# Making the one-hots of two message-sum loops on GpSimd instead of VectorE, in an eight-layer graph network kernel

## The chip, the cores and the metric

The kernel runs on one core of a Trainium2 chip. Times are device microseconds (us) of that core for one execution of the whole program; a kernel's time is the median of its runs.

The core has five engines with a program each, which wait for one another only by semaphores. PE (TensorE) multiplies matrices, DVE (VectorE) and ACT (ScalarE) work on rows, POOL (GpSimd) is a programmable vector engine and also issues the indirect DMAs, and SP (SyncE) issues the plain ones.

## The reference, cut to what matters

The program is a residual network of eight layers over a graph with 625 nodes (256 features each) and 20,000 edges that are sorted by destination. Four graph layers alternate with four feed-forward layers. What matters here are the sums over edges of the attention graph layer ("layer 1") and of the last graph layer ("layer 3"):

```
# layer 1: eight heads of 32, one weight per edge and head
out[n] = sum over edges e with dst[e] = n of  w[e, head] * h[type[e], src[e]]      / sum of w
# layer 3: two heads of 128
out[n] = sum over edges e with dst[e] = n of  alpha[e, head] * (v[src[e]] + e_proj[e])   / sum of alpha
```

The weights are a softmax over the edges of one destination. All of it is in 32-bit floats.

## The kernel before, in words

The edges are kept in T = 162 tiles of 128 edges (a multiple of U = 6), each of which belongs to one of W = 5 windows of P = 125 destination nodes. A sum over edges is one matrix product for each tile: a one-hot matrix (128 edges x 125 nodes, 1 where the edge's destination is the node) is the stationary operand, the tile's messages (128 x 265 in layer 1, 128 x 258 in layer 3) are the moving operand, and the product is added in PSUM to the sums of the tile's window. In the trace such a product is two weight loads and two matmuls, since the operands are 32-bit.

The one-hot of a tile is one instruction, `onehot_of` (line 794): an iota row of 125 is compared with the tile's column of local destinations. It goes into one of three slots of `oh`.

The loops over tiles are written by `tiles` (line 369 is its hardware loop): the first six tiles stand by themselves, then a loop runs 26 times with six tiles in its body. Each engine has its own copy of the loop. On PE, `window_of` reads the windows of the next six tiles from SBUF into a register once in each pass through the body (line 813), and takes three bits of it for each tile; `add_up` (line 819) is the product, and it raises the semaphore `l1m_product` or `l3m_product`.

Layer 1's message loop: SP loads rows of `he_tab` into six slots of `hx` (line 1329). DVE waits until the product three tiles back is done, makes the one-hot (line 794), waits for the row and multiplies it by the eight weights into one of three slots of `msg1` (line 1475, raising `l1m_messages`). ACT waits for the same product and appends nine columns of weights (line 1422, `l1m_weights`). PE waits for both semaphores (lines 1379 and 1380), computes the window's address and multiplies.

Layer 3's message loop: SP loads rows of `ve_tab` into six slots of `ve` (line 1803). DVE waits for the product three tiles back, copies the two weights (line 1933), makes the one-hot (line 794) and weighs the second half of the row (line 1936, raising the semaphore called `l3m_onehots`). ACT weighs the first half (line 1888, `l3m_messages`). PE waits for both and multiplies.

POOL's program is straight, without loops. It issues the gathers of a layer's first pass over the tiles (line 779, 162 indirect DMAs for each loop) and has nothing to do in the two message loops. In layers 1 and 3 the first pass computes the scores, with one-hots of its own from line 794 in the same three slots, which PE turns (line 1362 in layer 1, line 1831 in layer 3); then come the maxima over edges, and then the message loop.

Of the kernel before, what the change touches and what calls it, by code (L numbers as in the profile page):

```python
# [15 lines left out]
P, W = 125, 5  # L16
EP = 128
U = 6
T = (E + W * (EP - 1)) // EP
# [135 lines left out]
def build(nc, d, places, widths):  # L155
# [4 lines left out]
    with ctx:  # L160
# [5 lines left out]
        def sem(name):  # L166
            if name not in sems:
                sems[name] = ctx.enter_context(nc.semaphore(name))
            return sems[name]
# [8 lines left out]
        iota = sb("iota", [128, T])  # L178
# [202 lines left out]
        def wait_over(eng, name, value):  # L381

            if not isinstance(value, int) or value > 0:
                eng.wait_ge(sem(name), value)
# [385 lines left out]
        def gathers(pool, loop, idx, table, buf, free, keep=False):  # L770


            for t in range(T):
                i, b = divmod(t, U)
                if t >= U:
                    pool.wait_ge(sem(free), t - U + 1)
                    if keep:
                        pool.wait_ge(sem(f"stored{b}"), stored(loop, i))
                pool.indirect_dma_start(buf[:, b, :], None, table,  # L779
                                        bass.IndirectOffsetOnAxis(ap=idx[:, t:t + 1], axis=0)).then_inc(sem(f"gathered{b}"), 16)  # L780
# [11 lines left out]
        def onehot_of(dve, t, slot):  # L792

            return dve.tensor_scalar(oh[:, slot, :], iota[:, 0:P], field(t, DLOC), None, ALU.is_equal)  # L794
# [22 lines left out]
        def add_up(pe, loop, w, onehot, part, n):  # L817

            pe.matmul(PSUM[0:P, ds(w, n)], onehot, part, start=False, stop=False).then_inc(sem(loop + "_product"), 1)  # L819
# [512 lines left out]
        def l1_pool(pool):  # L1332
            pool.wait_ge(sem("indices_ready"), 1)
            for k in range(2):
                pool.wait_ge(sem(f"h_written{k}"), 16 * NR)
            gathers(pool, "l1s", idx_hs, h_tab, hx, "l1s_kept", True)

        def l1_tensor(pe):
            wait_blob(pe, 2)
            wn, wtv, at = G1.w("Wn", r=NR, k=2), G1.w("WT", r=NR, k=2), G1.w("attn", k=2)  # L1340
            for r in range(NR):
                wait_bank(pe, "l1_v", r)
                for f in range(2):
                    for k in range(2):
                        ins = pe.matmul(bank("l1_v", r)[:, 16 * f:16 * f + 16], wn[:, r, k, 128 * f:128 * f + 128],
                                        at[:, k, :], start=k == 0, stop=k == 1)
                full(ins)
            wait_empty(pe, "l1_v")
            xnt_tensor(pe, 2)
            wait_empty(pe, "xnt2")  # L1350
            nodes(pe, "l1_s", XNT, vt, 128)
            for r in range(NR):
                nodes(pe, f"l1_h{r}", XNT, wtv[:, r], C)
            wait_empty(pe, f"l1_h{NR - 1}")

            def scores(i, b):
                w = window_of(pe, i, b, 1)
                if tile := tile_at(i, b):
                    _, t, s = tile
                    pe.wait_ge(sem("l1s_onehots"), t + 1)  # L1360
                    wait_over(pe, "l1s_copied", t - 1)
                    pe.transpose(PS[s % 2][0:P, 0:128], oh[:, s % 3, :], ident[:, :]).then_inc(sem("l1s_turned"), 1)
                if tile := tile_at(i, b, 1):
                    i1, t, s = tile
                    pe.wait_ge(sem("l1s_copied"), t + 1)
                    wait_over(pe, "l1s_picked", t - 1)
                    pe.matmul(PS[2 + s % 2][:, 0:NR * NH], ohT1[:, s % 2, :], s16_any[:, ds(pe.scalar_reg_alu(ALU.logical_shift_right, w, 2), NR * NH)],  # L1367
                              start=True, stop=True).then_inc(sem("l1s_product"), 1)
            tiles(pe, scores, 3)
            edge_max_tensor(pe, 0, NH, mv1, sc1)  # L1370
            wait_empty(pe, "amax0")
            open_sums(pe, 265)
            pe.wait_ge(sem("weights1_ready"), 1)

            def body(i, b):
                w = window_of(pe, i, b, 1)
                if tile := tile_at(i, b, 1):
                    _, t, s = tile
                    pe.wait_ge(sem("l1m_messages"), t + 1)
                    pe.wait_ge(sem("l1m_weights"), t + 1)  # L1380
                    add_up(pe, "l1m", w, oh[:, s % 3, :], msg1[:, s % 3, :], C + 9)
            tiles(pe, body, 1)
            close_sums(pe, "l1m", 265)

# [42 lines left out]
        def l1_vector(dve):  # L1427
# [40 lines left out]
            def body(i, b):  # L1468
                if tile := tile_at(i, b):
                    i0, t, s = tile  # L1470
                    wait_over(dve, "l1m_product", t - 2)
                    onehot_of(dve, t, s % 3)
                    dve.wait_ge(sem(f"rows_loaded{s}"), (i0 + 1) * 16)
                    w8 = wt9[:, ds(t, 1), 0:8].rearrange("p a h -> p (a h)")
                    dve.tensor_tensor(msg1[:, s % 3, 0:C].rearrange("p (h d) -> p h d", h=NH),  # L1475
                                      hx[:, s, 0:C].rearrange("p (h d) -> p h d", h=NH),
                                      w8.unsqueeze(2).broadcast_to((128, NH, HD)), ALU.mult).then_inc(sem("l1m_messages"), 1)
# [299 lines left out]
        def l3_sync(sp):  # L1777
            wait_empty(sp, "l3_v")
            for lo, hi in NODE_PARTS:
                sp.dma_start(kv_tab.rearrange("(p w) c -> p (w c)", w=W)[lo:hi], kvb[lo:hi].rearrange("p w c -> p (w c)"))\  # L1780
                    .then_inc(sem("kv_written"), 16)

            def body(i, b):
                if tile := tile_at(i, b):
                    _, t, s = tile
                    wait_over(sp, "l3_turned", t - U + 1)
                    sp.dma_start(ea[:, s, 0:128], turn_tab[ds(t, 1), :, :].rearrange("a p c -> p (a c)"))\
                        .then_inc(sem(f"features_back{s}"), 16)
                    sp.dma_start(ea[:, s, 128:256], msg_tab[ds(t, 1), :, :].rearrange("a p c -> p (a c)")).then_inc(sem(f"features_back{s}"), 16)
                if tile := tile_at(i, b, 5):  # L1790
                    _, t, s = tile
                    sp.wait_ge(sem("l3_values"), t + 1)
                    sp.dma_start(ve_tab[ds(t, 1), :, :].rearrange("a p c -> p (a c)"), ve[:, s, :])\
                        .then_inc(sem(f"stored{s}"), 16)
            tiles(sp, body, 5)
            for b in range(U):
                sp.wait_ge(sem(f"stored{b}"), stored("l3", T // U))

            def load(i, b):
                i, t, s = tile_at(i, b)  # L1800
                wait_over(sp, "l3m_messages", t - U + 1)
                wait_over(sp, "l3m_onehots", t - U + 1)
                sp.dma_start(ve[:, s, :], ve_tab[ds(t, 1), :, :].rearrange("a p c -> p (a c)")).then_inc(sem(f"values_loaded{s}"), 16)
            tiles(sp, load)

        def l3_pool(pool):
            pool.wait_ge(sem("kv_written"), 32)
            gathers(pool, "l3", idx_src, kv_tab, kvg, "l3_scored")

        def l3_tensor(pe):  # L1810
            wait_blob(pe, 6)
# [34 lines left out]
            def sums(i, b):  # L1846
                w = window_of(pe, i, b, 1)
                if tile := tile_at(i, b, 1):
                    _, t, s = tile
                    pe.wait_ge(sem("l3m_messages"), t + 1)  # L1850
                    pe.wait_ge(sem("l3m_onehots"), t + 1)
                    add_up(pe, "l3m", w, oh[:, s % 3, :], msg3[:, s % 3, :], C + 2)
            tiles(pe, sums, 1)
# [39 lines left out]
        def l3_vector(dve):  # L1893
# [35 lines left out]
            def sums(i, b):  # L1929
                if tile := tile_at(i, b):  # L1930
                    i0, t, s = tile
                    wait_over(dve, "l3m_product", t - 2)
                    dve.tensor_copy(msg3[:, s % 3, C:C + 2], sc3[:, ds(t, 1), :].rearrange("p a h -> p (a h)"))
                    onehot_of(dve, t, s % 3)
                    dve.wait_ge(sem(f"values_loaded{s}"), (i0 + 1) * 16)
                    dve.tensor_scalar(msg3[:, s % 3, 128:256], ve[:, s, 128:256], sc3[:, ds(t, 1), 1], None, ALU.mult)\
                        .then_inc(sem("l3m_onehots"), 1)
            tiles(dve, sums)
            dve.wait_ge(sem("l3m_taken"), W)
            wait_empty(dve, "l3_skip")  # L1940
# [110 lines left out]
```

## Time and profile before

| what | value |
|---|---|
| time before, median of 3 runs | 2376.77 us (2374.12 to 2379.84) |
| the profiled execution: its own time | 2380.72 us |
| the profiled execution: its span | 2378.9 us |
| mean granted clock of PE | 0.905 of full speed |
| PE busy | 1884.6 us (79% of the span) |
| DVE busy | 1266.1 us (53%) |
| ACT busy | 757.7 us (32%) |
| POOL busy | 774.0 us (33%) |
| layer 1's message loop | 1068 to 1190 us in the span |
| layer 3's message loop | 2159 to 2283 us in the span |

"Busy" is the time in which an engine had an instruction at work. PE's weight loads stand apart as PEld, and the small instructions of an engine's sequencer (registers, branches, waits) as PEldq, DVEq and so on. The span is what the profiler recorded; the execution's own time is 1.8 us longer. The two loops together are some 246 us, a tenth of the program.

### The profile page before, as it was taken

How to read it: one execution, taken by the hardware profiler on the slowest of the kernel's cores; microseconds unless marked ns; L12 is line 12 of the kernel's file. 1: busy time of each engine (PE TensorE's matmuls, PEld its weight loads, DVE VectorE, ACT ScalarE, POOL GpSimd, SP SyncE). 2: the span in 40 equal slices, each digit the busy share in tenths (PEclk: the TensorE clock that was granted, in tenths of full speed). 3: DMA queues.
4: the chain of work that ended last, by engine and by line, in shares of the span. 5: the costliest groups of instructions: out<-in, count | busy, mean ns of one | idle time of the engine just before them, and what ended most of it. 6: DMA issues, size and time to landing. Idle time of an engine off the chain costs nothing.

```text
span 2378.9 us, 42021 instructions
## 1 busy us (share of the span) xinstructions
PE 1884.6 (79%) x7179; PEld 1229.5 (52%) x7180; DVE 1266.1 (53%) x4768; ACT 757.7 (32%) x2472; POOL 774.0 (33%) x821
## 2 busy tenths in 40 slices
PE   4676666667799877738866888798998999996779
PEld 3233333334578655524445222477887777773357
DVE  7875555553212155467743777301112777777853
ACT  4002222222243333322232777412002334434541
POOL 0037777773000277710001777200000555540000
PEclk9999999999798855559977999998999999998989
DMA  4026666665101577725520555600003999984610
GB/s 167 0 70 171 170 169 171 168 171 184 71 1 43 152 210 208 202 60 175 168 93 27 156 156 156 216 1 33 1 1 116 282 283 290 288 267 126 177 55 12
DMA packets 240224, 324.80 MB, mean 137 GB/s; under 512 B 35115, under 2 KB 201899, under 8 KB 237351
## 3 DMA queue, kind: packets, MB, share of 16 engines
q0 software_dynamic: 46656, 144.21, 23.4%
q1 hardware_dynamic: 193508, 179.85, 23.3%
q8 instruction: 30, 0.49, 0.1%
q14 instruction: 30, 0.25, 0.0%
HBM read 251.74 MB, written 72.19 MB: 136 GB/s over the span
## 4 chain that ended last, share of the span: by engine, by line
PE 41%; DMA 21%; issue 12%; DVE 10%; POOL 8%; ACT 5%; DVEq 1%; SPq 1%; ACTq 0%; POOLq 0%
PE PSUM L754 13%; DMA arena_gnn<-xn_tab,arena_gnn 11%; PE PSUM L732 10%; PE PSUM L819 6%; POOL arena_gnn L779 5%; DMA arena_gnn<-h_tab,idx_hs 4%; DMA arena_gnn<-msg_tab 4%; POOL arena_gnn L864 3%; PE PSUM L1837 3%; DVE arena_gnn L1475 2%; PE PSUM L1838 1%; PE PSUM L703 1%; ACT arena_gnn L1888 1%; DVE arena_ffn L583 1%; PE PSUM L757 1%
## 5 line engine op out<-in xcount | busy, mean ns | idle before, releaser
L819 PE MATMUL PSUM<-arena_gnn,oh 128*125 128x265 f32 (+2 forms) x972 | 375.2, 506 | 82.7 <-DVE arena_gnn L1475 22.7
L819 PEld LDWEIGHTS PSUM<-arena_gnn,oh 128*125 128x125 f32 x972 | 145.8, 189 | 312.0 <-issue 311.5
L779 POOL DMA_INDIRECT arena_gnn<-kv_tab,idx_src x162 | 153.1, 945 | 473.1 <-DMA kv_tab<-arena_gnn 333.5
L794 DVE TENSOR_SCALAR oh<-iota,srt 128x125 f32<-128x125 f32 x810 | 253.1, 313 | 84.2 <-PE PSUM L819 67.2
L779 POOL DMA_INDIRECT arena_gnn<-xn_tab,idx_src x162 | 155.7, 961 | 328.4 <-DMA xn_tab<-XNV 279.3
L779 POOL DMA_INDIRECT arena_gnn<-h_tab,idx_hs x162 | 154.0, 951 | 305.9 <-DMA h_tab<-arena_gnn 250.3
L754 PE MATMUL PSUM<-arena_ffn 128*125 128x256 f32 (+1 forms) x1080 | 234.8, 376 | 1.1 <-ACT arena_ffn L741 1.1
L754 PEld LDWEIGHTS PSUM<-arena_ffn 128*125 128x125 f32 x1080 | 202.2, 194 | 31.8 <-ACT arena_ffn L741 2.1
L864 POOL DMA_INDIRECT arena_gnn<-in_blob_dram,idx_src x162 | 153.6, 948 | 197.8 <-DVE typ L592 146.8
L898 PE MATMUL PSUM<-arena_gnn 128*128 128x256 f32 x324 | 113.8, 433 | 129.1 <-ACT arena_gnn L931 129.0
L1172 DVE SCALAR_TENSOR_TENSOR X<-PSUM,arena_ffn,X 125x256 f32<-125x256 f32 x120 | 58.1, 484 | 241.8 <-PE PSUM L754 238.5
L1837 PE MATMUL PSUM<-arena_gnn 128*128 128x256 f32 x648 | 170.8, 386 | 0.0
L875 POOL DMA_INDIRECT arena_gnn<-xn_tab,arena_gnn x162 | 153.5, 948 | 49.3 <-issue 49.3
L819 PE MATMUL PSUM<-arena_gnn 128*125 128x512 f32 x324 | 166.9, 597 | 2.4 <-DVE arena_gnn L971 2.4
L1697 ACT ACTIVATE arena_gnn<-arena_gnn,typ 128x256 f32<-128x256 f32 x324 | 146.7, 501 | 65.1 <-DMA arena_gnn<-xn_tab,idx_src 49.9
L898 PEld LDWEIGHTS PSUM<-arena_gnn 128*128 128x128 f32 x324 | 48.4, 188 | 209.6 <-ACT arena_gnn L931 209.6
L974 DVE TENSOR_TENSOR arena_gnn<-arena_gnn 128x256 f32<-128x256 f32 x162 | 69.2, 427 | 159.6 <-DMA arena_gnn<-xn_tab,arena_gnn 159.6
L933 ACT ACTIVATE since<-arena_gnn 128x1 f32 (+1 forms) x162 | 32.9, 203 | 316.8 <-DMA arena_gnn<-xn_tab,arena_gnn 316.8
L1367 PE MATMUL PSUM<-arena_gnn 125*128 x324 | 110.4, 444 | 26.2 <-ACT arena_gnn L1409 21.1
L1837 PEld LDWEIGHTS PSUM<-arena_gnn 128*128 128x128 f32 x648 | 110.8, 191 | 10.5
L1367 PEld LDWEIGHTS PSUM<-arena_gnn 125*128 125x128 f32 x324 | 81.2, 311 | 61.1 <-issue 55.6
L1904 DVE TENSOR_TENSOR arena_gnn<-PSUM,arena_gnn 128x256 f32<-128x256 f32 x162 | 68.7, 424 | 79.9 <-PE PSUM L1838 72.8
(330 smaller groups left out, 3340.8 us busy)
## 6 DMA issues: line engine op xcount, KB each, us to landing
he_tab<-arena_gnn SPq DMA_DIRECT2D x162, 128.0 KB
arena_gnn<-he_tab SPq DMA_DIRECT2D x162, 128.0 KB, 2.1
ve_tab<-arena_gnn SPq DMA_DIRECT2D x162, 128.0 KB
arena_gnn<-ve_tab SPq DMA_DIRECT2D x162, 128.0 KB, 2.2
arena_ffn<-in_blob_dram SPq DMA_DIRECT2D x10, 2048.0 KB, 11.9
msg_tab<-arena_gnn SPq DMA_DIRECT2D x162, 64.0 KB
turn_tab<-arena_gnn SPq DMA_DIRECT2D x162, 64.0 KB
arena_gnn<-turn_tab SPq DMA_DIRECT2D x162, 64.0 KB
```

The lines of the kernel that those rows point to most:

```text
L732: ins = pe.matmul(bank(stage, u)[:, 0:n], w, r, start=j == 0, stop=j == len(todo) - 1)
L754: ins = pe.matmul(bank(stage, v)[0:P, 0:n], a[:, k, P * v:P * v + P], w[:, k, :], start=k == 0, stop=k == K - 1 and bias is None)
L779: pool.indirect_dma_start(buf[:, b, :], None, table, bass.IndirectOffsetOnAxis(ap=idx[:, t:t + 1], axis=0)).then_inc(sem(f"gathered{b}"), 16)
L794: return dve.tensor_scalar(oh[:, slot, :], iota[:, 0:P], field(t, DLOC), None, ALU.is_equal)
L819: pe.matmul(PSUM[0:P, ds(w, n)], onehot, part, start=False, stop=False).then_inc(sem(loop + "_product"), 1)
L864: pool.indirect_dma_start(er0[:, s, :], None, d["blob8"].rearrange("p (c r) -> (p c) r", r=RW), bass.IndirectOffsetOnAxis(ap=idx_row[:, k: ...
L875: pool.indirect_dma_start(xg0[:, s, :], None, xn_tab, bass.IndirectOffsetOnAxis(ap=er0[:, s, REC + SRC_I:REC + SRC_I + 1].bitcast(i32), ax ...
L898: pe.matmul(PS[5 + s % 3][:, C:2 * C], f54T[:, s % 2, :], wc, start=True, stop=True).then_inc(sem("l0_gate"), 1)
L974: dve.tensor_tensor(gx0[:, s0 % 2, :], er0[:, s0, 0:C], xg0[:, s0, 0:C], ALU.mult).then_inc(sem("l0_gx"), 1)
L1367: pe.matmul(PS[2 + s % 2][:, 0:NR * NH], ohT1[:, s % 2, :], s16_any[:, ds(pe.scalar_reg_alu(ALU.logical_shift_right, w, 2), NR * NH)], sta ...
L1697: ins = act.activation(msg2[:, s % 3, k * C:(k + 1) * C], xg2[:, s, 0:C], ACT.Copy, scale=typ[:, ds(t, 1), k])
L1837: pe.matmul(PS[2 + s % 2][:, 0:C], eT[:, s % 2, k, :], we[:, k, :], start=k == 0, stop=k == 1)
```

## The change

POOL makes the one-hots of both message loops, in its straight program, behind the gathers of the same layer. It first waits until PE has turned all 162 one-hots of the score loop; then for each tile it waits for the product three tiles back and writes the one-hot. DVE no longer does. PE waits for a third semaphore in each tile of both loops. The semaphore that DVE raised in layer 3 is renamed `l3m_halves`.

```diff
@@ l1_pool
             gathers(pool, "l1s", idx_hs, h_tab, hx, "l1s_kept", True)
+            sum_onehots(pool, "l1m", "l1s_turned")
+
+        def sum_onehots(pool, loop, last):
+            pool.wait_ge(sem(last), T)
+
+            for t in range(T):
+                wait_over(pool, loop + "_product", t - 2)
+                pool.tensor_scalar(oh[:, t % 3, :], iota[:, 0:P], srt[:, t, DLOC - 1:DLOC], None, ALU.is_equal).then_inc(sem(loop + "_onehots"), 1)
@@ l1_tensor, message loop
                     pe.wait_ge(sem("l1m_messages"), t + 1)
                     pe.wait_ge(sem("l1m_weights"), t + 1)
+                    pe.wait_ge(sem("l1m_onehots"), t + 1)
                     add_up(pe, "l1m", w, oh[:, s % 3, :], msg1[:, s % 3, :], C + 9)
@@ l1_vector, message loop
                     wait_over(dve, "l1m_product", t - 2)
-                    onehot_of(dve, t, s % 3)
                     dve.wait_ge(sem(f"rows_loaded{s}"), (i0 + 1) * 16)
@@ l3_sync
                 wait_over(sp, "l3m_messages", t - U + 1)
-                wait_over(sp, "l3m_onehots", t - U + 1)
+                wait_over(sp, "l3m_halves", t - U + 1)
@@ l3_pool
             gathers(pool, "l3", idx_src, kv_tab, kvg, "l3_scored")
+            sum_onehots(pool, "l3m", "l3_turned")
@@ l3_tensor, message loop
                     pe.wait_ge(sem("l3m_messages"), t + 1)
+                    pe.wait_ge(sem("l3m_halves"), t + 1)
                     pe.wait_ge(sem("l3m_onehots"), t + 1)
@@ l3_vector, message loop
                     dve.tensor_copy(msg3[:, s % 3, C:C + 2], sc3[:, ds(t, 1), :].rearrange("p a h -> p (a h)"))
-                    onehot_of(dve, t, s % 3)
                     dve.wait_ge(sem(f"values_loaded{s}"), (i0 + 1) * 16)
                     dve.tensor_scalar(msg3[:, s % 3, 128:256], ve[:, s, 128:256], sc3[:, ds(t, 1), 1], None, ALU.mult)\
-                        .then_inc(sem("l3m_onehots"), 1)
+                        .then_inc(sem("l3m_halves"), 1)
```

## Rows read from the trace of the kernel before

**Rows 1.** Busy time by stretch, 100 us of each message loop (columns named in the row).
```profile
core 0: us, PE busy (x) PEld busy (x) DVE busy (x) ACT busy (x) POOL busy (x), PEclk, DMA share, GB/s
1080.00:1180.00 100.00, 81.23 (x276) 40.13 (x274) 80.16 (x275) 29.14 (x138) 0.00 (x0) 1.00 0.61 179
2170.00:2270.00 100.00, 78.98 (x270) 39.54 (x270) 80.39 (x403) 53.51 (x134) 0.00 (x0) 1.00 0.60 175
```
**Rows 2.** Groups, layer 1's message loop: busy us, mean ns | idle before, releaser.
```profile
L819 PE MATMUL PSUM<-arena_gnn,oh 128*125 128x265 f32 x324 | 98.7, 441 | 25.0 <-DVE arena_gnn L1475 22.7 <-issue 0.7
L1475 DVE TENSOR_TENSOR arena_gnn<-arena_gnn 128x256 f32<-128x256 f32 x162 | 68.0, 420 | 0.0
L819 PEld LDWEIGHTS PSUM<-arena_gnn,oh 128*125 128x125 f32 x324 | 49.0, 190 | 74.7 <-issue 74.4
L794 DVE TENSOR_SCALAR oh<-iota,srt 128x125 f32<-128x125 f32 x162 | 46.1, 284 | 26.2 <-PE PSUM L819 22.0 <-ACT arena_gnn L1416 1.4
```
**Rows 3.** The timeline of layer 1's loop: start us, us, engine, line [idle before <-releaser].
```profile
1123.40 0.29 PEld L819 LDWEIGHTS PSUM<-arena_gnn,oh 128*125 128x125 f32 x2 [1.21 <-issue]
1123.91 0.29 PEld L819 LDWEIGHTS PSUM<-arena_gnn,oh 128*125 128x125 f32 x2 [0.22 <-issue]
1124.26 0.21 ACT L1422 ACTIVATE arena_gnn<-arena_gnn 128x9 f32 x1 [1.29 <-PE PSUM L819]
1124.29 0.29 DVE L794 TENSOR_SCALAR oh<-iota,srt 128x125 f32<-128x125 f32 x1 [0.71 <-PE PSUM L819]
1124.45 0.29 PEld L819 LDWEIGHTS PSUM<-arena_gnn,oh 128*125 128x125 f32 x2 [0.25 <-issue]
1124.49 0.42 DVE L1475 TENSOR_TENSOR arena_gnn<-arena_gnn 128x256 f32<-128x256 f32 x1
...
1125.23 0.29 PEld L819 LDWEIGHTS PSUM<-arena_gnn,oh 128*125 128x125 f32 x2 [0.49 <-issue]
...
1126.30 0.29 PEld L819 LDWEIGHTS PSUM<-arena_gnn,oh 128*125 128x125 f32 x2 [0.25 <-issue]
...
1127.75 0.29 PEld L819 LDWEIGHTS PSUM<-arena_gnn,oh 128*125 128x125 f32 x2 [1.16 <-issue]
```
**Rows 4.** Lines 813, 1380 and 1329, min/median/max ns: PE's window read, its wait, SP's load.
```profile
L813 PEldq TENSOR_LOAD <-widi x192: 295/302/721, 162.6 to 2280.8; - x192
L1380 PEldq EVENT_SEMAPHORE  x162: 51/51/51, 1069.0 to 1188.6; - x162
L1329 SPq DMA_DIRECT2D arena_gnn<-he_tab x162: 332/333/822, 1028.0 to 1183.9; - x162
```
**Rows 5.** The timeline of layer 3's message loop.
```profile
2219.33 0.29 PEld L819 LDWEIGHTS PSUM<-arena_gnn,oh 128*125 128x125 f32 x2 [1.16 <-issue]
...
2220.20 0.17 DVE L1933 COPY arena_gnn<-arena_gnn 128x2 f32 x1 [0.26 <-PE PSUM L819]
...
2220.24 0.40 ACT L1888 ACTIVATE arena_gnn<-arena_gnn 128x128 f32<-128x128 f32 x1 [1.11 <-PE PSUM L819]
2220.35 0.29 DVE L794 TENSOR_SCALAR oh<-iota,srt 128x125 f32<-128x125 f32 x1
...
2220.55 0.28 DVE L1936 TENSOR_SCALAR arena_gnn<-arena_gnn 128x128 f32<-128x128 f32 x1
...
2221.26 0.29 PEld L819 LDWEIGHTS PSUM<-arena_gnn,oh 128*125 128x125 f32 x2 [0.57 <-issue]
...
2222.32 0.29 PEld L819 LDWEIGHTS PSUM<-arena_gnn,oh 128*125 128x125 f32 x2 [0.22 <-issue]
2223.81 0.29 PEld L819 LDWEIGHTS PSUM<-arena_gnn,oh 128*125 128x125 f32 x2 [1.20 <-issue]
```
**Rows 6.** POOL's groups of the whole program: the instructions that aren't gathers.
```profile
L488 POOL MEMSET arena_gnn<- 128x3200 f32 x1 | 2.8, 2766 | 0.0
L487 POOL MEMSET arena_gnn<- 128x256 f32 x1 | 0.3, 309 | 0.0
L490 POOL COPY XNV<-arena_ffn 125x5 f32<-125x5 f32 x1 | 0.2, 236 | 2.0 <-DMA arena_ffn<-in_blob_dram 2.0
```
**Rows 7.** DVE with and without gathers on POOL: line 794 in two stretches, line 974.
```profile
L794 DVE TENSOR_SCALAR oh<-iota,srt x162: 277/286/289, 1068.4 to 1187.5; 128x125 f32<-128x125 f32 x162
...
L794 DVE TENSOR_SCALAR oh<-iota,srt x162: 275/280/523, 812.2 to 1019.9; 128x125 f32<-128x125 f32 x162
...
L974 DVE TENSOR_TENSOR arena_gnn<-arena_gnn x162: 426/427/429, 162.1 to 568.9; 128x256 f32<-128x256 f32 x162
```
**Rows 8.** Groups of DVE, the message loop of the layer between (POOL gathers beside it).
```profile
L794 DVE TENSOR_SCALAR oh<-iota,srt 128x125 f32<-128x125 f32 x162 | 60.0, 370 | 49.0 <-PE PSUM L819 45.2
```

## The prediction

> **What bounds the kernel now.** I read the busy time by stretch first. Both message loops leave DVE busy for 80 us in 100 and PE for 79 to 81, at a granted clock of 1.00, which is the level of 2.4 GHz [rows 1]. So neither engine is full, and removing work from DVE can't be worth that work. The groups of layer 1's loop say who waits: PE waits 22.7 us for DVE's messages, DVE waits 22.0 us for PE's product, and the weight loads have 74.4 us of idle time behind nothing but PE's own sequencer [rows 2]. The timeline shows the order in it [rows 3]. There the pairs of weight loads, one for each tile, start at 1123.40, 1123.91, 1124.45, 1125.23, (one between), 1126.30, 1127.75. The reader is to see two things.
>
> First, a ring: the pair at 1123.40 leads to the product whose end releases ACT at 1124.26 and DVE's one-hot at 1124.29; the messages run from 1124.49 to 1124.91, and the pair that needs them starts at 1125.23. That is 1.83 us for three tiles (there are three slots), made of 0.89 to the one-hot, 0.20 to the messages, 0.42 of messages and 0.32 to the pair.
>
> Second, a jump: once in six tiles two pairs are 1.45 us apart, though the messages were there. PE turns back in its loop and reads the next windows, of which the read alone takes 302 ns [rows 4]. Without waiting, two pairs are 0.51 us apart.
>
> So one pass over six tiles takes 1127.75 - 1123.40 = 4.35 us: 1.05 for the two tiles that were ready, 1.85 for a turn of the ring, 1.45 for the jump. Layer 3 has the same shape [rows 5]: 2223.81 - 2219.33 = 4.48 us. From the pair at 2219.33 it is 0.87 to DVE's copy, 0.35 more to the weighing at 2220.55, 0.28 for that, and 0.43 to the pair at 2221.26: 1.93 for the turn.
>
> **What the change removes.** In both loops 162 one-hots of 0.284 us leave DVE, 46.1 us of busy time in layer 1 [rows 2]. On the path, only what a turn of the ring gets shorter by counts, once in a pass. In layer 1 DVE now starts the messages 0.20 after the one-hot; behind the product's wait it will need one more register instruction instead, which I estimate at 0.08, so the turn goes from 1.83 to about 1.71. The sixth pair of a pass then starts 0.14 earlier (0.12, and a little for DVE, which now follows the tiles without delay), and 26 passes give 3.6 us. In layer 3 the weighing starts about 0.20 behind the copy instead of 0.35; with the backlog that the third tile no longer has I take 0.20 for a pass, 5.2 us. Together -8.8 us is what there is to gain, if POOL costs nothing. The floor under it is PE's own pace, 5 x 0.51 + 1.45 = 4.00 us for a pass, and SP's, whose loads take 333 ns each [rows 4].
>
> **What it adds on POOL.** The trace has no such instruction on POOL. A copy of five elements took 236 ns, which is below one of 125; memsets of 256 and 3200 elements took 309 and 2766 ns, 0.83 ns for an element, and 236 plus 120 of these is 336 ns [rows 6]. From above I can only bound it by twice that slope and a little more for the compare, about 0.50. I take 0.30 for the time in which it holds what it needs of SBUF, between 0.236 and 0.336, and 0.34 until its semaphore. It starts where ACT does, 0.86 after the pair, since its wait is for the same product. By itself its turn is 0.86 + 0.34 + 0.43 = 1.63, below 1.71: hidden. It would decide from 0.42 us in both, and reach the time of before at 0.54 in layer 1 and 0.64 in layer 3. What POOL does ahead of the loops (the wait for the last turned one-hot, the first three one-hots) lies beside the maxima, 48 us in layer 1 (the last one-hot of the scores starts at 1019.9, the first of the sums at 1068.4 [rows 7]), and costs nothing. Behind the loops POOL's next gathers wait for tables that are stored long after.
>
> **What it adds on PE.** Each tile has a third wait. The second wait costs an instruction of its own now, of 51 ns [rows 4]. The third is for the same value of the same register; if it shares that instruction it costs 0, if it gets one of its own about 0.1 (a tile's five sequencer instructions fill the 0.51 between two pairs). I take 0 and keep 0.1.
>
> **What it puts beside each other.** This decides. DVE's one-hot never took more than 289 ns in the loop where POOL was idle, and up to 523 ns in the score loop with POOL's gathers beside it [rows 7]; in the loop of the layer between its mean was 370 ns [rows 8]. So POOL and DVE do hold each other up at SBUF. A multiplication with both inputs in SBUF, line 974, was not held up by gathers: 426 to 429 ns [rows 7]. But a gather streams no operand, and the new one-hot does. Whether the messages of layer 1 (the same form as line 974) wait for it is open from both sides: by nothing, or by all of it. I take all of it, because the one-hots of rows 7 show that the two don't share but wait.
>
> The SBUF — State Buffer page of the Trainium skill (Who interferes with whom) states this against the change: VectorE with two SBUF inputs contends with a GpSimd instruction that reads SBUF and not with one that only writes, the later of the two being blocked for the other's whole length. By that rule the sum is the one below, and without it the -8.8 us above; line 974 beside gathers agrees with its second half, and no row bears out the first.
>
> Layer 1, worked through from a pair at 0, with products every 0.51 to 0.54: POOL 0.86 to 1.16, messages 1.16 to 1.58; POOL 1.58 to 1.88, messages to 2.30; POOL to 2.60, messages to 3.02; the pair that needs these, the sixth of the pass, starts at 3.34. Now it is at 1126.30 - 1123.40 = 2.90. So +0.44 for a pass, and 26 passes make +11.4 us. Layer 3 the same way, with the weighing of 0.28 in the messages' place (it is of the one-hot's own form): POOL 0.86 to 1.16, weighing to 1.44, POOL to 1.74, weighing to 2.02, POOL to 2.32, weighing to 2.60, and the pair at 3.03 against 2222.32 - 2219.33 = 2.99 now: +0.04, so +1.0 us. The sum is +12.4 us. The profiled execution took 2380.7 us, 3.9 above the median of the runs, within their spread; the sum is made on it and put on the median: 2376.8 + 12.4 = 2389.2.
>
> **The rivals.**
> Free POOL: the messages don't wait for POOL. For it speaks line 974's 429 ns at most, against it rows 7 and 8. The time is 2376.8 - 8.8 = 2368.0.
> Short hold: POOL and DVE exclude each other only while elements stream, so that a hold is about 0.2. Then layer 1 gives 0.86 + 3 x (0.2 + 0.42) + 0.32 = 3.04, +0.14 or +3.6 us, at the most, and layer 3 gains 0.26, bounded by 0.20: -5.2 us. The time is 2375.2: no change that can be told.
> Slow one-hot: nobody is blocked, but POOL needs 0.65 us from start to semaphore. Its turn is 1.94, 0.11 over layer 1's and equal to layer 3's; with three in a row and POOL full, a pass in either takes at least 6 x 0.65 = 3.9, so only the turn counts: +2.9 us, 2380. At 0.8 a pass takes 4.8, and both loops together gain 20 us: 2397.
> Third wait by itself: 0.1 on each tile of which four lie on the pass: +0.4 x 52 = +21 us less the gain of 8.8, so 2389. It decides as soon as PE's sequencer has one more instruction in each tile.
>
> **How the numbers follow.** Blocked as worked out: 0.50. Free POOL: 0.28. Short hold: 0.12. Slow one-hot or a third wait by itself: 0.10. The bounds of the blocked case are a hold of 0.236 (layer 1 +6, layer 3 -4: 2379) and one of 0.40 (layer 1 +19, layer 3 +9: 2405). The range reaches from just under the free case, 2366, to 2402. This measurement can tell 0.2%, 4.8 us, from no change. Faster by more: the free case, with a rest of the short hold, 0.30. Slower by more: nearly all of the blocked and the slow cases, 0.53. Within: 0.17.
>
> **What would show it.** Right: in layer 1 DVE's line 1475 has a mean well over 420 ns, or starts late with POOL as its releaser; a pass takes about 4.8 us, so that the loop is 11 us longer than its 122, while layer 3's stays within 3 us; PE's idle time stands under DVE or POOL. Wrong: line 1475 stays at 420 ns with POOL busy beside it (free POOL), or POOL's one-hot has a mean over 0.5 us (slow one-hot), or PE shows a second EVENT_SEMAPHORE for each tile and pairs never closer than 0.6 us (third wait).

## The result, and the profile after

The changed kernel takes 2387.1 us (median of 6 runs, 2385.9 to 2389.0) against 2377.1 us (6 runs, 2374.1 to 2379.8): a ratio of 1.0044, with a 95% interval of 1.0031 to 1.0057. It is slower by 10 us. The forecast was 2389.2, so the direction and the size came out. How they came about is another matter: of the two terms that made them, one was wrong by a factor of nearly two and the other stood on the wrong engine.

The busy time by stretch, with the columns of [rows 1] (the second stretch begins 5 us later, with its loop):

```profile
1080.00:1180.00 100.00, 76.83 (x252) 36.62 (x250) 53.91 (x126) 26.59 (x126) 90.19 (x125) 1.00 0.57 164
2175.00:2275.00 100.00, 79.87 (x265) 38.92 (x266) 62.30 (x265) 53.08 (x132) 80.58 (x133) 1.00 0.60 174
```

In [rows 1] DVE was busy for 80 us in 100 in both loops. Now it is 54 and 62, and POOL, which was idle, is the busiest engine, with 90 and 81. PE does less in layer 1's stretch: 252 matmuls instead of 276, 126 tiles instead of 138. In layer 3's it does 265 instead of 270. So nearly all of the loss is in layer 1. From the start of its first weight load to that of its last, its loop takes 130.3 us (1069.0 to 1199.3) instead of 119.7 (1069.3 to 1189.0), layer 3's 123.3 (2164.9 to 2288.2) instead of 121.4 (2160.4 to 2281.8).

The groups of the two loops, to be read against [rows 2] (layer 1 first):

```profile
L1344 POOL TENSOR_SCALAR oh<-iota,srt 128x125 f32<-128x125 f32 x159 | 114.7, 734 | 59.9 <-PE PSUM L819 58.5
L819 PE MATMUL PSUM<-arena_gnn,oh 128*125 128x265 f32 x324 | 102.0, 442 | 32.3 <-DVE arena_gnn L1483 27.0 <-ACT arena_gnn L1431 4.6 <-issue 0.5
L1483 DVE TENSOR_TENSOR arena_gnn<-arena_gnn 128x256 f32<-128x256 f32 x162 | 69.6, 432 | 61.7 <-PE PSUM L819 53.6 <-ACT arena_gnn L1425 1.4
...
L819 PE MATMUL PSUM<-arena_gnn,oh 128*125 128x258 f32 x324 | 100.1, 436 | 25.1 <-POOL oh L1344 19.5 <-DVE arena_gnn L1945 3.7 <-issue 0.5
L1344 POOL TENSOR_SCALAR oh<-iota,srt 128x125 f32<-128x125 f32 x159 | 97.2, 624 | 47.8 <-PE PSUM L819 46.4
...
L1945 DVE TENSOR_SCALAR arena_gnn<-arena_gnn 128x128 f32<-128x128 f32 x162 | 50.3, 311 | 4.5 <-issue 0.3
```

The reader is to see three things. POOL's one-hot has a mean of 734 ns in layer 1 and of 624 ns in layer 3, for the same instruction. DVE's multiplication (line 1483, formerly 1475) went from 420 to 432 ns: it hardly gets longer. And in layer 1 PE's idle time is put down to DVE, 27.0 us, though DVE has more idle time than ever.

What PE waited for, in layer 1's loop before (first line) and after (us in total, times, longest), shows what that idle time is:

```profile
PE PSUM L819 <- DVE arena_gnn L1475: 22.7, 26, 3.5
```
```profile
PE PSUM L819 <- DVE arena_gnn L1483: 27.0, 39, 3.5
PE PSUM L819 <- ACT arena_gnn L1431: 4.6, 13, 0.4
```

Before, there was one such wait of 0.74 to 0.83 us for each pass, and a first one of 3.5. It lay at the jump, where the messages had long been ready. The timeline before has it so, the messages of the tile first and then its matmuls:

```profile
1121.91 0.42 DVE L1475 TENSOR_TENSOR arena_gnn<-arena_gnn 128x256 f32<-128x256 f32 x1
...
1123.41 1.53 PE L819 MATMUL PSUM<-arena_gnn,oh 128*125 128x265 f32 x5 [0.79 <-DVE arena_gnn L1475]
```

The messages end at 1122.33, over a microsecond ahead. So this idle time is the jump in PE's own loop, and it is in the 27.0 us too. What is new are 26 waits of about 0.35 us, half of them put down to ACT and half to DVE. They lie at the turn of the ring. A wait for several semaphores is put down to one, and the timeline shows that it was another: POOL's.

Layer 1's timeline after, weight loads and POOL:

```profile
1122.67 0.29 PEld L819 LDWEIGHTS PSUM<-arena_gnn,oh 128*125 128x125 f32 x2 [1.16 <-issue]
1123.23 0.29 PEld L819 LDWEIGHTS PSUM<-arena_gnn,oh 128*125 128x125 f32 x2 [0.26 <-issue]
1123.48 2.10 POOL L1344 TENSOR_SCALAR oh<-iota,srt 128x125 f32<-128x125 f32 x3 [0.42 <-PE PSUM L819]
1123.56 1.49 DVE L1483 TENSOR_TENSOR arena_gnn<-arena_gnn 128x256 f32<-128x256 f32 x3 [1.02 <-PE PSUM L819]
1123.74 0.29 PEld L819 LDWEIGHTS PSUM<-arena_gnn,oh 128*125 128x125 f32 x2 [0.22 <-issue]
...
1124.79 0.29 PEld L819 LDWEIGHTS PSUM<-arena_gnn,oh 128*125 128x125 f32 x2 [0.76 <-issue]
1125.43 0.29 PEld L819 LDWEIGHTS PSUM<-arena_gnn,oh 128*125 128x125 f32 x2 [0.35 <-issue]
1126.00 0.29 PEld L819 LDWEIGHTS PSUM<-arena_gnn,oh 128*125 128x125 f32 x2 [0.28 <-issue]
```

The turn of the ring, 1.83 us in [rows 3], is 1124.79 - 1122.67 = 2.12 us. The product of the first pair releases POOL at 1123.48 and DVE at 1123.56. DVE's messages for that tile, 0.43 long, end at 1123.99, so they would have been in time for a pair at 1124.31. POOL's one-hot is the first of a row of three that fills 2.10 us; the first of them takes 0.88 us in the trace, until 1124.36, and 0.43 later the pair starts. 0.81 + 0.88 + 0.43 = 2.12. The sixth pair of the pass is at 1126.00, 3.33 us after the first. In [rows 3] it was 2.90; the forecast put it at 3.34.

In layer 3 the pairs of a pass stand so:

```profile
2220.34 0.29 PEld L819 LDWEIGHTS PSUM<-arena_gnn,oh 128*125 128x125 f32 x2 [1.21 <-issue]
...
2222.22 0.29 PEld L819 LDWEIGHTS PSUM<-arena_gnn,oh 128*125 128x125 f32 x2 [0.56 <-issue]
...
2223.40 0.29 PEld L819 LDWEIGHTS PSUM<-arena_gnn,oh 128*125 128x125 f32 x2 [0.31 <-issue]
2224.85 0.29 PEld L819 LDWEIGHTS PSUM<-arena_gnn,oh 128*125 128x125 f32 x2 [1.16 <-issue]
```

The turn is 1.88 us, a little under the 1.93 of [rows 5], but then the two next pairs are 0.6 apart, which is POOL's pace, and the sixth is 3.06 behind the first (2.99 before, 3.03 forecast).

Taking the mean over the last 25 passes of each loop, from the starts of the weight loads, gives the numbers by which the experiments are compared: 4.374 us before and 4.785 after in layer 1, 4.463 and 4.522 in layer 3. Layer 1's is steady from one execution to the next (4.374 and 4.373 for kernels that do the same there); layer 3's is not: three kernels with DVE's one-hots there gave 4.415, 4.463 and 4.567 (a fourth, the one that prices POOL's forms, 4.468). A change of 0.1 in layer 3 is therefore not told from none. The span of the profiled executions grew by only 6.4 us, because 5.8 us were shorter between the two loops, in layers that the change does not touch and that differ by such amounts among all the traces here.

### The profile page after: what moved, and what is told of

Read it like the earlier page. It is cut to its first block, busy times and chain, and to the rows that moved or that the text cites. A ratio compares the mean times of both kernels' runs of the same rounds, so it can differ in the third digit from the quotient of the medians.

```text
span 2385.3 us, 41845 instructions
## 1 busy us (share of the span) xinstructions
PE 1892.8 (79%) x7179; PEld 1230.6 (52%) x7180; DVE 1218.3 (51%) x4444; ACT 758.0 (32%) x2472; POOL 989.0 (41%) x1145
## 4 chain that ended last, share of the span: by engine, by line
PE 42%; DMA 20%; POOL 12%; issue 11%; DVE 8%; ACT 4%; SPq 1%; DVEq 1%; ACTq 0%; POOLq 0%
PE PSUM L754 13%; DMA arena_gnn<-xn_tab,arena_gnn 11%; PE PSUM L732 10%; PE PSUM L819 8%; POOL arena_gnn L779 5%; POOL oh L1344 4%; DMA arena_gnn<-msg_tab 4%; POOL arena_gnn L864 3%; DMA arena_gnn<-h_tab,idx_hs 3%; PE PSUM L1846 3%; PE PSUM L1847 1%; PE PSUM L703 1%; DVE arena_ffn L583 1%; PE PSUM L757 1%; DMA he_tab<-arena_gnn 1%
## 5 line engine op out<-in xcount | busy, mean ns | idle before, releaser
L819 PE MATMUL PSUM<-arena_gnn,oh 128*125 128x265 f32 (+2 forms) x972 | 381.5, 508 | 88.7 <-DVE arena_gnn L1483 27.0
L1344 POOL TENSOR_SCALAR oh<-iota,srt 128x125 f32<-128x125 f32 x324 | 215.4, 678 | 114.7 <-PE PSUM L819 104.9
L794 DVE TENSOR_SCALAR oh<-iota,srt 128x125 f32<-128x125 f32 x486 | 157.3, 324 | 56.7 <-PE PSUM L819 43.5
```

Of the source, the lines that this page charges most:

```text
L1344: pool.tensor_scalar(oh[:, t % 3, :], iota[:, 0:P], srt[:, t, DLOC - 1:DLOC], None, ALU.is_equal).then_inc(sem(loop + "_onehots"), 1)
```

## The experiments

The theory after the result: POOL's one-hot takes about 0.6 us by itself, and in layer 1 it is POOL that is held up, by DVE's multiplication with two operands in SBUF. The rivals: it is merely slow; the third wait costs PE; DVE is held up, as the forecast had it.

### POOL's one-hots in layer 1 only

```diff
-            sum_onehots(pool, "l3m", "l3_turned")
...
+                    onehot_of(dve, t, s % 3)
                     dve.wait_ge(sem(f"values_loaded{s}"), (i0 + 1) * 16)
```

> Edit: POOL makes the one-hots of layer 1's message loop only; layer 3's is as before. In the changed kernel's trace layer 1's loop got 10.6 us longer (119.5 to 130.1 us between its first and last pair of weight loads) and layer 3's 1.8 us. Theory (POOL's one-hot, 0.595 us by itself, is held up by the message multiplication of DVE, which reads two operands from SBUF): nearly all of the loss is layer 1's, so 2387 us (+10), with POOL's one-hot at a mean near 0.73 us. Rival (the one-hot is just slow, the same in both loops): the loss would be shared by the loops, and one of them alone would bring about half, 2382 us. Rival (the third wait costs PE): half as well.

Measured: 2387.5 us, ratio 1.0038 (1.0025 to 1.0051); a pass in layer 1 takes 4.767 us, POOL's one-hot 728 ns in the mean. Within the intervals layer 1 alone is the whole loss. That the loss is shared evenly, which would be a ratio of 1.0022, is out.

### The third wait alone

DVE makes the one-hots as in the kernel before and raises a semaphore for each, and PE waits for it, in layer 3 likewise:

```diff
+                    onehot_of(dve, t, s % 3).then_inc(sem("l1m_onehots"), 1)
...
                     pe.wait_ge(sem("l1m_weights"), t + 1)
+                    pe.wait_ge(sem("l1m_onehots"), t + 1)
```

> Edit: PE's third wait alone. DVE makes all one-hots as before, but raises a semaphore for each and PE waits for it in both loops, as in the changed kernel. Theory: the third wait shares the instruction of the second and costs nothing; 2377 us within 2, passes of 4.37 and 4.46 us as before. Rival (a wait of its own, about 0.1 us of PE's sequencer in each tile): passes of 4.7 to 4.8 us and some 2395 us.

Measured: ratio 0.9989 (0.9977 to 1.0000), passes of 4.373 and 4.415 us. PE's sequencer still has one wait instruction for each tile, where [rows 4] had one, and pairs still come 0.51 us apart:

```profile
L1388 PEldq EVENT_SEMAPHORE  x162: 51/51/51, 1066.4 to 1185.6; - x162
```

The third wait costs nothing measurable, and no instruction was added for it.

### Layer 1's weights in PSUM

```diff
+        w_up = PSUM[:, 5 * 512:5 * 512 + T * 8].rearrange("p (t h) -> p t h", h=8)
...
+            for k in range(0, T, 64):
+                n = min(64, T - k)
+                act.activation(w_up[:, k:k + n, :], wt9[:, k:k + n, 0:8], ACT.Copy).then_inc(sem("weights_up"), 1)
...
-                    w8 = wt9[:, ds(t, 1), 0:8].rearrange("p a h -> p (a h)")
+                    w8 = w_up[:, ds(t, 1), :].rearrange("p a h -> p (a h)")
```

> Edit: the changed kernel, but the eight weights of layer 1's messages are copied to PSUM once (three ACT instructions, about 1.5 us), and the message multiplication reads one operand from SBUF and one from PSUM. Theory (hold-up by the second SBUF operand): POOL's one-hot falls from a mean of 0.734 to 0.60 us in layer 1, the pass from 4.785 to about 4.5 us, the loop gets 6 to 8 us shorter, and the kernel takes 2380 to 2383 us. Rival (the one-hot is slow whatever DVE does): its mean stays at 0.73, the pass at 4.78, and the kernel takes 2388 us, the copies being added.

Measured: 2379.9 us, ratio 1.0008 (0.9998 to 1.0018); a pass in layer 1 takes 4.446 us instead of 4.785. The groups of layer 1's loop in this kernel:

```profile
L1345 POOL TENSOR_SCALAR oh<-iota,srt 128x125 f32<-128x125 f32 x158 | 92.2, 599 | 25.9 <-PE PSUM L819 23.2
L1487 DVE TENSOR_TENSOR arena_gnn<-arena_gnn,PSUM 128x256 f32<-128x256 f32 x158 | 66.7, 422 | 51.5 <-PE PSUM L819 44.7
```

and POOL's row of that stretch, min/median/max in ns:

```profile
L1345 POOL TENSOR_SCALAR oh<-iota,srt x158: 597/599/602, 1068.3 to 1185.2; 128x125 f32<-128x125 f32 x158
```

DVE's instruction is as long as before and does the same; only its second operand comes from elsewhere. POOL's falls from 734 ns in the mean and 882 at most to 597 to 602, without an exception. This settles what makes the one-hot longer in layer 1, and it is the larger part of the loss: 0.34 of the 0.41 us that a pass had got longer. What is left, 0.07 us for a pass, is what a one-hot of 0.6 us costs by itself: 0.86 + 0.60 + 0.43 = 1.89 us for the turn by the forecast's own terms, where it was 1.83.

### A shadow on POOL

The kernel before, with this on POOL behind the gathers of layers 1 and 3, into slots that nobody reads:

```diff
+                wait_over(pool, loop + "_product", t - 2)
+                wait_over(pool, loop + "_shadow", t - 2)
+                pool.tensor_scalar((oh_b1 if loop == "l1m" else oh_b3)[:, t % 3, :], iota[:, 0:P], srt[:, t, DLOC - 1:DLOC], None, ALU.is_equal).then_inc(sem(loop + "_shadow"), 1)
```

> Edit: the kernel before, with a shadow on POOL: POOL makes the same one-hots on the same waits into slots that nobody reads, while DVE makes the real ones; PE has two waits. So POOL's speed can't be on the path, and only what its reading costs DVE is left. DVE waits for POOL once behind each loop. Theory: POOL is the one that waits, DVE's multiplication stays within 0.44 us in the mean, DVE's one-hots and the weighing (a single SBUF operand) get longer by 0.02 to 0.05 us each, and the kernel takes 2377 to 2383 us. Rival, the forecast's step (DVE waits for POOL's whole instruction): multiplication at 0.6 us or more, passes of 4.8 us and more, 2390 us or more.

Measured: 2386.1 us, ratio 1.0034 (1.0019 to 1.0049), passes of 4.655 and 4.597 us. This is above what the theory said, and the groups of layer 1's loop tell why:

```profile
L1485 DVE TENSOR_TENSOR arena_gnn<-arena_gnn 128x256 f32<-128x256 f32 x161 | 66.4, 413 | 0.0
L794 DVE TENSOR_SCALAR oh<-iota,srt 128x125 f32<-128x125 f32 x160 | 59.1, 370 | 21.1 <-PE PSUM L819 21.0
```

The multiplication stays at 413 ns: the forecast's step is wrong in this form. But DVE's own one-hot goes from the 284 ns of [rows 2] to 370, which is 0.09 us and not the 0.02 to 0.05 that I had expected, and in layer 3 its median goes from 286 to 318 ns. Three one-hots that are 0.09 longer in one turn of the ring come to 0.26 us, about the 0.28 by which layer 1's pass got longer (an estimate from these rows). So POOL costs DVE something even where nobody in the loop waits for POOL: the one-operand instruction pays, not the two-operand one. The changed kernel had taken just that instruction off DVE.

### The price of POOL's instruction by itself

In the kernel before, POOL runs these ahead of its first work, 12 of each, one behind the other:

```diff
+w = (1, 63, 125, 250)[form]
+ins = pool.tensor_scalar(o[:, 0:w], zeros[:, 0:w], col, None, ALU.is_equal)
...
+ins = pool.tensor_scalar(o[:, 0:125], zeros[:, 0:125], 3.0, None, ALU.is_equal)
...
+ins = pool.tensor_copy(o[:, 0:125], zeros[:, 0:125])
...
+ins = pool.memset(o[:, 0:125], 0.0)
```

> Edit: the kernel before, and POOL runs 84 instructions by themselves in its idle time behind the first layer, each waiting for the one ahead: one-hots of 1, 63, 125 and 250 columns against a column of the table, one of 125 against a constant, a copy of 125, a memset of 125; 12 of each. DVE waits for them ahead of layer 1's score loop. Theory: a fixed price of some 0.2 us as in the copy of five elements, and about 3 ns for each element, so 0.23, 0.40, 0.60 and 0.98 us. Rival (a high fixed price for reading the table's column, 0.83 ns for an element as in the memsets): 0.50, 0.55, 0.60 and 0.70, and the one against a constant well below 0.60.

The groups of POOL's forms, 12 of each:

```profile
L1993 POOL TENSOR_SCALAR oh<-zeros,srt 128x250 f32<-128x250 f32 x12 | 11.9, 991 | 1.1
L1993 POOL TENSOR_SCALAR oh<-zeros,srt 128x125 f32<-128x125 f32 x12 | 7.2, 602 | 1.1
L1995 POOL TENSOR_SCALAR oh<-zeros 128x125 f32<-128x125 f32 x12 | 7.2, 599 | 1.0
L1993 POOL TENSOR_SCALAR oh<-zeros,srt 128x63 f32<-128x63 f32 x12 | 5.4, 450 | 1.1
L1997 POOL COPY oh<-zeros 128x125 f32<-128x125 f32 x12 | 3.5, 294 | 0.7
L1993 POOL TENSOR_SCALAR oh<-zeros,srt 128x1 f32<-128x1 f32 x12 | 3.5, 288 | 13.8 <-DVE typ L989 12.8
...
L1999 POOL MEMSET oh<- 128x125 f32 x12 | 2.4, 204 | 0.7
```

One of the twelve with 250 columns took 1884 ns and one of those against a constant 1377 ns; without these two the means are 910 and 528. So the compare costs 0.28 us and 2.5 ns for an element: 0.284, 0.447, 0.602, 0.909 for 1, 63, 125 and 250. A copy of the same 125 elements costs 0.294 and a memset 0.204. The theory's line was right within 0.07, the rival's slope wrong. Of the rival's reason a part is there: against a constant the compare is 0.07 shorter than against the table's column.

The GPSIMD Engine Reference page of the Trainium skill (Engine selection) calls one-input work on GpSimd "roughly line-rate"; with the memsets' 0.83 ns an element [rows 6] taken for that rate, my estimate is that 125 elements would add 0.1 us to the price of one. The copy of 125 stays within that, at 0.06 us above the copy of five (0.294 against 0.236); the compare does not, and adds 0.32.

### Six slots for POOL's one-hots

```diff
-                wait_over(pool, loop + "_product", t - 2)
-                pool.tensor_scalar(oh[:, t % 3, :],
+                wait_over(pool, loop + "_product", t - 5)
+                pool.tensor_scalar((oh_six1 if loop == "l1m" else oh_six3)[:, t % U, :],
...
-                    add_up(pe, "l1m", w, oh[:, s % 3, :], msg1[:, s % 3, :], C + 9)
+                    add_up(pe, "l1m", w, oh_six1[:, s, :], msg1[:, s % 3, :], C + 9)
```

> Edit: the changed kernel with six slots for POOL's one-hots instead of three (in dead parts of the arena), so POOL waits for the product six tiles back; messages keep three slots. Theory: POOL's turn (0.86 + 0.60 to 0.88 + 0.43 us for three tiles) was what ended last, and with six slots only its pace counts: 6 x 0.73 = 4.4 us for a pass in layer 1, which is the pass of before, and 6 x 0.62 = 3.7 in layer 3, so there DVE's shorter turn decides, 4.2 to 4.3 us. Kernel 2370 to 2377 us. Rival (the loss is in what POOL's reading does to DVE, whatever the slots): 2385 us or more.

Measured: 2363.8 us, ratio 0.9958 (0.9943 to 0.9973): faster than the kernel before. Passes of 4.153 and 4.340 us. POOL's one-hot is 657 ns in the mean in layer 1, and DVE's multiplication 443. With POOL's one-hot no longer ending the turn, what remains of the change is DVE's shorter turn: 0.22 us for a pass in layer 1 and 0.12 in layer 3, where the forecast's free case had 0.14 and 0.20. The theory had the order of the kernels right, and its 4.4 us for a pass in layer 1 wrong: POOL's one-hot is shorter (657 ns instead of 734), so six of them take 3.9 us, less than the pass. The kernel is below the 2370 to 2377 us that it gave, also for the reason that the kernel before took 2372.7 us beside it and not 2377.

### Six slots for everything, with DVE's and with POOL's one-hots

The same slots, and six for the messages too (DVE, ACT and, in one of the two kernels, POOL wait for `t - 5`):

```diff
-                    wait_over(dve, "l1m_product", t - 2)
+                    wait_over(dve, "l1m_product", t - 5)
...
-                    dve.tensor_tensor(msg1[:, s % 3, 0:C].rearrange("p (h d) -> p h d", h=NH),
+                    dve.tensor_tensor(msg1[:, s, 0:C].rearrange("p (h d) -> p h d", h=NH),
```

> Edit: the kernel before (one-hots on DVE) with six slots for one-hots and for messages in both loops. Theory (the ring over three slots is what the passes wait for, not DVE's work, 0.53 us for a tile): a pass falls to PE's own pace, 5 x 0.51 + 1.46 = 4.0 to 4.1 us in both loops, 26 x (0.3 + 0.4) = 16 to 20 us less, 2357 to 2361 us. Rival (DVE's work bounds the loops, which was the idea of moving the one-hots): no change, 2377 us.

> Edit: the changed kernel (one-hots on POOL) with six slots for one-hots and for messages. Theory: PE's pace decides in layer 3 (4.0 to 4.1 us for a pass, POOL's 6 x 0.62 = 3.7 below it); in layer 1 POOL's pace while held up, 6 x 0.73 = 4.4, decides. So 8 to 10 us slower than the same slots with DVE's one-hots: 2366 to 2369 us. Rival (POOL is held up less once it no longer starts with DVE): equal to DVE's one-hots within 2 us.

Measured: with DVE's one-hots 2355.9 us, ratio 0.9917 (0.9890 to 0.9943), passes of 4.084 and 4.088 us; with POOL's 2353.7 us, ratio 0.9908 (0.9884 to 0.9932), passes of 4.088 and 4.084 us. The busy time of layer 1's loop (columns as in [rows 1]), POOL's kernel first:

```profile
1080.00:1170.00 90.00, 73.10 (x265) 38.66 (x264) 60.19 (x133) 27.72 (x132) 90.00 (x133) 1.00 0.65 192
```
```profile
1080.00:1170.00 90.00, 72.82 (x265) 38.67 (x264) 74.86 (x265) 27.77 (x132) 0.00 (x0) 1.00 0.66 194
```

Both are some 20 us faster than the kernel before (by the medians 17 and 19, against 2372.7 us in the 9 runs beside them), and the same as one another within the intervals: DVE's work, 75 us in 90, was never the bound. What the passes waited for was the ring over three slots. Where it is gone, PE's own pace stands in both: five pairs 0.51 to 0.56 apart and a jump of 1.45 to 1.50. POOL's work, 90 in 90, does not lengthen the pass either, but it has no idle time left in layer 1; whether it would bound a loop in which PE were faster no run shows. My theory for POOL's kernel was wrong and its rival right: I had taken the length under hold-up, 0.73 us, for the pace. POOL's instructions in this kernel still show 703 ns in the mean, but a pass of 4.088 us leaves 0.68 for each, and the timeline has seven of them in 4.69 us:

```profile
1099.71 4.69 POOL L1346 TENSOR_SCALAR arena_gnn<-iota,srt 128x125 f32<-128x125 f32 x7
```

So where POOL's instructions follow without a gap, their spans overlap by some 0.02 us, and a mean in the groups is too long by so much. These are the fastest two kernels of the study.

### Half a one-hot

```diff
-pool.tensor_scalar(oh[:, t % 3, :], iota[:, 0:P], srt[:, t, DLOC - 1:DLOC], None, ALU.is_equal)
+pool.tensor_scalar(oh[:, t % 3, 0:63], iota[:, 0:63], srt[:, t, DLOC - 1:DLOC], None, ALU.is_equal)
```

> Edit: the changed kernel, but POOL writes only 63 of a one-hot's 125 columns in both loops (the other 62 keep what the score loop left in the slot, so the sums of those nodes are wrong); nothing else differs. By itself such an instruction takes 0.447 us instead of 0.602. Theory (POOL's turn ends last in both loops, 0.86 + its length + 0.43 us for three tiles): 0.15 us less once in a pass in layer 3, until DVE's turn decides, 4.3 us for a pass (4.52 now); in layer 1, where two one-hots of a pass follow one another on POOL, 0.2 to 0.3 us less, 4.5 to 4.6 us (4.785 now). About 10 us less than the changed kernel, the time of before within 3. Rival (the loss is only what POOL's reading does to DVE's instructions): less than 3 us gained.

Measured: 2376.2 us, ratio 1.0000 (0.9985 to 1.0015), passes of 4.580 and 4.326 us. All three as the theory had it. Its one-hots have medians of 667 ns in layer 1 and 468 ns in layer 3, against 447 by themselves; with 125 columns it was 794 in layer 1 against 602. So the hold-up, some 0.2 us, does not shrink with the instruction.

### A copy in place of the compare

```diff
-pool.tensor_scalar(oh[:, t % 3, :], iota[:, 0:P], srt[:, t, DLOC - 1:DLOC], None, ALU.is_equal)
+pool.tensor_copy(oh[:, t % 3, :], iota[:, 0:P])
```

> Edit: the changed kernel, but POOL copies the iota row into the slot instead of comparing it (so the sums are not the reference's). By itself a copy of 125 elements takes 0.294 us: the length that the forecast gave to POOL's one-hot. Theory (POOL is the one held up, and DVE hardly): layer 1's pass at 4.25 to 4.45 us, layer 3's at 4.2 to 4.3 us, the kernel 0 to 8 us below the time of before. Rival, the forecast's step (DVE's multiplication waits for all of a POOL instruction of this length): a pass of 4.8 us in layer 1 and 4.5 us in layer 3, 9 to 12 us above the time of before.

Measured: 2369.6 us, ratio 0.9961 (0.9946 to 0.9975), passes of 4.189 and 4.325 us. Layer 1's pass is a little below what the theory gave, layer 3's a little above; the rival's figures are far off. This is the test of the forecast's arithmetic at the forecast's own length, and it fails: had DVE waited for all of POOL's 0.3 us, layer 1's pass would have been 4.8 us. The groups of layer 1's loop in this kernel:

```profile
L1483 DVE TENSOR_TENSOR arena_gnn<-arena_gnn 128x256 f32<-128x256 f32 x162 | 73.5, 456 | 42.1 <-PE PSUM L819 29.7 <-issue 3.9 <-ACT arena_gnn L1425 1.4
...
L1344 POOL COPY oh<-iota 128x125 f32<-128x125 f32 x159 | 47.2, 297 | 112.0 <-PE PSUM L819 112.0
```

Here it is the other way round than in the changed kernel: POOL's copy is nearly as long as by itself (297 against 294 ns) and DVE's multiplication pays, 456 instead of 420 ns. That is 0.036 us, not 0.3.

## Why the prediction was right in its sum and wrong in two of its steps

**What bounds the loops: right.** The ring over three slots and PE's jump were read from [rows 3], and the six-slot kernels confirm both. One reading was wrong: "PE waits 22.7 us for DVE's messages". These waits are the jumps, as shown above. The sum does not use them. That removing DVE's work isn't worth that work held: with the ring gone, DVE with one-hots and without ran the same passes.

**What the change removes: right in sum, its halves less so.** The free case said 0.14 us for a pass in layer 1, 0.20 in layer 3, and 8.8 us together. Six slots for POOL's one-hots gave 0.22 and 0.12, over 26 passes 8.9 us. The copy in place of the compare, which keeps three slots, gave 0.19 and 0.14, which are 8.4 us.

**The length of POOL's one-hot: wrong, by a factor of 1.8.** This is the first step that failed: "0.34 until its semaphore", with 0.50 as the upper bound. It is 0.602. I had no row of a compare on POOL, took a copy and added the slope of memsets, and gave the compare itself next to nothing above it. The compare's slope is 2.5 ns for an element, three times the memset's 0.83. In the sum of the slow case, 0.65 us and nobody held up, I had worked out +2.9 us; layer 3, with 0.624, shows what that looks like: a turn of 1.88. There "only the turn counts" was wrong too: the two pairs behind the turn came 0.6 apart, at POOL's pace, and not 0.51 to 0.57.

**Who waits for whom: wrong engine.** This is the second: "whether the messages of layer 1 wait for it is open", and "I take all of it". The messages get longer by 0.01 us in the changed kernel and by 0.04 beside the copy. It is POOL's one-hot that gets longer, from 0.602 to as much as 0.88, when it meets the multiplication; with the second operand in PSUM it does not. The mechanism that I named, that a multiplication with two operands in SBUF and a reading POOL instruction get in each other's way, is shown; that the later one is blocked for the other's whole length is not. The SBUF — State Buffer page of the Trainium skill (SBUF: two separate sides) says that the one of the two that starts first has the shared ports for its whole instruction, and that the other is blocked fully. The trace bears out the pairing of the forms, and neither the order nor the price: POOL starts first, at 1123.48 against 1123.56, and is the one made longer, by 0.28, where the other's length is 0.43. Why it is the compare that pays here, and beside a copy the multiplication, no run shows.

**Why the sum came out.** The forecast had three tiles of POOL's 0.30 and DVE's 0.42 one behind the other, 0.72 for a tile. What happened was 0.73 for a tile of POOL alone: 0.6 of its own and 0.13 of hold-up in the mean. Two errors of 0.3 and of -0.3 for a tile stood in the same place of the ring. In layer 3 it was 0.58 forecast and 0.62 measured. The copy experiment shows that this was luck: with POOL's instruction as short as I had taken it, the same kernel gains 9 us (ratio 0.9961).

**The third wait: right**, 0 and not 0.1. The rival's case is out by the experiment.

**What would show it.** I had named line 1483 "well over 420 ns" as the sign for my case, and POOL's mean "over 0.5 us" as the sign for the slow one. The trace showed 432 and 734: by my own signs the slow case, with a size that I had put at 2380 and that is 2387 once the hold-up is in it. The other signs for my case came out, a pass of about 4.8 us and a layer 1 longer by 11 us with layer 3 within 3 us. They follow from the size alone and could not tell the two apart.

## What to carry to other kernels

Look for the ring before moving work: where no engine is full and engines wait for one another in turn, the number of slots can set the pace. Here three more slots for one-hots and messages were worth some 20 us, while moving a third of VectorE's work to another engine was worth -10. An instruction on another engine has to be priced by its own form and width; a copy and a compare of 125 elements differed by a factor of two on GpSimd (0.294 and 0.602 us). And when the sum comes out, check the terms: a trace that shows the wrong engine getting longer is a miss, even at the right time.

## What the runs showed of the hardware that was not expected

- A GpSimd compare of 128 partitions cost 0.28 us and 2.5 ns for each element of a row (1 to 250 elements), against 0.294 us in all for a copy of 125 and 0.204 for a memset.
- Beside a VectorE multiplication with two operands in SBUF (0.42 us), a GpSimd compare of 0.602 us took up to 0.882 in the changed kernel; with one operand in PSUM it took 0.597 to 0.602.
- In the other direction VectorE's multiplication grew by 0.01 us in the mean in the changed kernel and by 0.04 beside a GpSimd copy, but a one-operand comparison on VectorE (0.284 us) grew to 0.370 in the shadow kernel.
- A third wait of TensorE's sequencer, for the same value as the second, added no instruction: one of 51 ns for each tile with two waits and with three.
